# Adding the low-rank terms of gate and up by products on halves and quarters of the array's rows

## The chip, the cores and the metric

The kernel runs on one core of a Trainium2 chip. Its engines are TensorE (PE in the rows, its weight loads PEld), VectorE (DVE), ScalarE (ACT), GpSimd (POOL) and the sync queue (SP), which issues the transfers. The metric is the time of one execution on the device in microseconds, lower is better.

## What is computed

A transformer layer: an attention branch and a mixture of experts on the same normed input, both added to it, for 8 batches of 512 tokens (4096 tokens), 256 channels. The attention has 16 heads of 16 channels with a causal mask. What the change touches is the fused linear of the experts, for 8 experts with 8 masks each, rank 8, inner width 176:

```python
def _fused_linear(x, W, qa, qb, scale, w):
    out = x @ W.T
    a = jnp.einsum('th,krh->tkr', x, qa)
    b = jnp.einsum('tkr,khr->tkh', a, qb)
    mix = jnp.einsum('tkh,tk->th', b, w)
    return out + scale[None, :] * mix

def expert(muW, gW, gqa, gqb, gs, uW, uqa, uqb, us, dW, dqa, dqb, ds, w):
    xe = x + w @ muW.T
    gate = jax.nn.silu(_fused_linear(xe, gW, gqa, gqb, gs, w))
    up = _fused_linear(xe, uW, uqa, uqb, us, w)
    return _fused_linear(gate * up, dW, dqa, dqb, ds, w)
```

`gate`, `up` and their low-rank terms are sums of products in fp32r. To keep the precision of fp32 the kernel writes each factor as a high part (rounded to fp32r) and a low part (the rest) and adds three products: high by high, low by high, high by low (`three_passes`, lines 84 to 86).

## The kernel before

Three phases follow each other: `project` (norm, q, k, v, router logits) and `route_and_share` (softmax and top 6, the shared expert) up to about 285 us of the trace; `experts`, which runs all experts and, woven into them, the whole attention, up to 1440 us; and `project_out`. The order of every engine's work is written out by hand; engines meet by semaphores.

`experts` walks 64 steps: expert e = 0 to 7, tile t = 0 to 7 of 512 tokens, n = 8e + t. `walk` unrolls the first and the last expert and loops over the other six in pairs. In step n TensorE does, in this order (`step` on TensorE, from line 1420): the 18 products of `from_x` into the banks gu 0 (gate, inner rows 0 to 127), gu 1 (up, the same rows) and gu 2 (the last 48 rows of both, gate in its rows 0 to 63 and up in 64 to 127); `low_rank2`, 6 products, for the down projection of step n - 1; `from_low`, which adds the low-rank and mask terms of gate and up and ends the three sums (`gu_done`); half of the output of step n - 1 (`out`, 6 products); `low_rank`, 6 products and one for the mask, of step n + 1; the other half of `out`. Between them stand the products of the attention at fixed places ("x0b", "x1a", "x1b", "x2a", "x2b", "L2", "O0", "LR", "O1"): row scores (line 1382), whose maxima VectorE takes (1057), transposed scores (1397), which ScalarE exponentiates (1199, 1202) and GpSimd masks (1284), and in even steps the mixing (1416). Two steps are one group of four heads, called a quad. After the place O1 of an odd step VectorE splits the maxima in three parts (`split_max`, lines 1065 to 1071), and TensorE transposes them at "x1a" of the next step.

The low-rank part. `low_rank(n)` gives 128 rows: 64 of gate, 64 of up. VectorE weights them (`weight`, line 1014, into `low`). Then four tensors of 128 rows are made, each 512 tokens wide:

- `gate_pair`: rows 0 to 63 gate's high part, rows 64 to 127 gate's low part. `up_pair`: rows 64 to 127 up's high part, rows 0 to 63 up's low part. ScalarE rounds the high parts (`round_low`, 1174, two operations of 64 rows), GpSimd takes the rests (`rest_low`, 1258, two).
- `gate_cat` and `up_cat`: a copy of the high part (`copy_low`, ScalarE, 1179, two operations) beside a stack of the router's weights for the masks, 24 rows: high, low, high of 8 masks. `gate_cat` holds this stack twice, at rows 64 (for this step) and 96 (for the next one's `low_rank`), `up_cat` at row 0. Each comes by a transfer of 48 KB of its own (`load_cats`, 887 and 889, and `load_next_cat`, 883).

The weights hold the low-rank factors doubled (`S_HI(m)`, the same in rows 0 to 63 and 64 to 127), so that one product on all rows adds high by high and low by high of one side; `S_LO(m)` holds their low parts beside the stacked mask factors ("cat"). `from_low` is eight products, of which two use 96 rows.

The weights of expert e + 1 come during expert e in five pieces through two raw buffers: a load, a scaling for the second and third part (`scale_second` on GpSimd, `scale_third` on VectorE), a rounding on ScalarE (1163, places in `ROUND_AT`), and a subtraction for the low part (GpSimd, 1276, places in `SPLIT_AT`). Piece 2, the low-rank factors, is 512 columns wide and is subtracted by VectorE instead (`split_second`, 1041), in t = 5 behind the maximum at "x2a". The mask factors are multiplied by the first weights on TensorE at t = 1 (`stack`, 1405), rounded by ScalarE (`round_cat`) and finished by VectorE (`finish_cat`, 1034). For expert 0 all of this is done ahead of the first step.

The sync queue issues transfers in one order a step (from line 944): in even steps the transposed maxima, `keep_y` and `load_v`; in odd steps the queries and keys of a later quad; then the replicated router weights (`load_wrep`, 874; `load_srep`, 893), the stacks, and the pieces.

## Time and profile before

| | us |
|---|---|
| median of 3 runs | 1515.79 (1515.30 to 1517.21) |
| the profiled execution, its own time | 1515.03 |
| span of its instructions | 1513.3 |
| TensorE busy in the span | 1332.3 |
| VectorE, GpSimd, ScalarE busy | 1007.5, 734.5, 706.4 |

TensorE's mean granted clock is 0.957 of full speed. How to read a row of a timeline: start, length, engine, line of the kernel, operation, output <- inputs, shape, count; in brackets how long the engine had been idle before it and what ended that. A shape such as 64*128 is the part of the array used, rows by columns, and 128x512 what streams through it. The recorded end of a product is modelled and overlaps the next product's start. A weight load's record (PEld) stands ahead of its product and may overlap the product before.

### The profile page before, as it was taken

What the parts mean: (1) busy time and instruction counts of PE and PEld (TensorE: products, weight loads), DVE (VectorE), ACT (ScalarE), POOL (GpSimd) and SP (SyncE); (2) the same over time, 40 slices, a digit from 0 to 9 for tenths busy, and PEclk for the clock granted to TensorE, in tenths of its full rate; (3) what the DMA queues carried; (4) which work ended last, traced back from release to release, by engine and by line L of the source; (5) the groups of instructions that cost most, each with busy time, mean ns of one, the idle gap of its engine ahead of it and who ended that gap; (6) DMA issues with size and microseconds to landing.
All of it is one profiled execution on the core that took longest, in us unless ns stands there. A gap on an engine that the chain in (4) does not pass through costs nothing. (4 is left out here: it accounts for less than half of the span.)

```text
span 1513.3 us, 25349 instructions
## 1 busy us (share of the span) xinstructions
PE 1332.3 (88%) x6528; PEld 890.0 (59%) x6528; DVE 1007.5 (67%) x2360; ACT 706.4 (47%) x1186; POOL 734.5 (49%) x774
## 2 busy tenths in 40 slices
PE   6886999588999999999999999989999999999855
PEld 4664777255566656566566655555666566665533
DVE  6876778556766776677667766666777667676433
ACT  3555445244444545455454554444445455544411
POOL 1334222246555556565455556555555565555524
PEclk9998999699999999999999999999999999999977
DMA  5776222223223333232332333223332232222235
GB/s 178 214 201 191 64 64 77 78 73 92 81 72 96 104 81 86 88 98 82 88 89 80 90 101 91 80 74 90 103 88 72 90 101 86 79 83 62 70 115 200
DMA packets 106987, 149.56 MB, mean 99 GB/s; under 512 B 17441, under 2 KB 55457, under 8 KB 105697
## 3 DMA queue, kind: packets, MB, share of 16 engines
q1 hardware_dynamic: 105696, 143.80, 32.2%
q0 software_dynamic: 1152, 4.19, 0.7%
q8 instruction: 54, 0.88, 0.2%
q14 instruction: 85, 0.69, 0.2%
HBM read 109.40 MB, written 38.14 MB: 97 GB/s over the span
## 5 line engine op out<-in xcount | busy, mean ns | idle before, releaser
L1304 POOL TENSOR_TENSOR h<-h,scalar_rep 128x512 f32<-128x512 f32 (+1 forms) x128 | 165.1, 1290 | 469.8 <-DVE h L1116 415.7
L1199 ACT ACTIVATE prob<-score_ps 128x512 f32<-128x512 f32 x256 | 152.7, 596 | 426.9 <-PE score_ps L1397 425.3
L1057 DVE CUSTOM_DVE_ANT_0 max_ps<-max_ps,causal_bf 128x128 f32<-128x128 f32 (+3 forms) x411 | 209.7, 510 | 125.0 <-PE max_ps L1382 119.1
L84 PE MATMUL expert_gu<-x_hi,expert_w 128*128 128x512 f32 x384 | 191.0, 498 | 7.1 <-issue 7.1
L1382 PE MATMUL max_ps<-k_stack,q_stack 96*128 96x128 bf16 (+3 forms) x411 | 132.1, 321 | 65.6 <-DVE row_max L1057 62.4
L1264 POOL TENSOR_TENSOR eh_lo<-h,eh_hi 128x512 fp32r<-128x512 f32 (+1 forms) x128 | 161.2, 1280 | 15.5 <-ACT eh_hi L1155 12.5
L85 PE MATMUL expert_gu<-x_lo,expert_w 128*128 128x512 f32 x384 | 154.9, 403 | 0.0
L1382 PEld LDWEIGHTS max_ps<-k_stack,q_stack 96*128 96x128 bf16 x411 | 40.3, 98 | 193.8 <-DVE row_max L1057 122.1
L86 PE MATMUL expert_gu<-x_hi,expert_w 128*128 128x512 f32 x384 | 154.2, 402 | 0.0
L1397 PE MATMUL score_ps<-q_stack,k_stack 99*128 99x512 bf16 (+3 forms) x512 | 123.6, 302 | 4.7 <-ACT prob L1202 2.8
L84 PE MATMUL expert_out<-eh_hi,expert_w 128*128 128x512 f32 x256 | 110.6, 432 | 2.9 <-DVE eh_lo L1022 1.5
L86 PE MATMUL expert_out<-eh_hi,expert_w 128*128 128x512 f32 x256 | 100.1, 391 | 0.0
L85 PE MATMUL expert_out<-eh_lo,expert_w 128*128 128x512 f32 x256 | 100.1, 391 | 0.0
L1027 DVE TENSOR_TENSOR y<-expert_out,y 128x512 f32<-128x512 f32 x128 | 88.1, 688 | 15.0 <-PE expert_out L86 13.8
L1284 POOL TENSOR_SCALAR_AFFINE_SELECT prob<-prob 128x256 f32<-128x256 f32 x256 | 94.5, 400 | 0.0
L1258 POOL TENSOR_TENSOR gate_pair<-low,gate_pair 64x512 fp32r<-64x512 f32 x64 | 82.0, 1281 | 16.5 <-ACT gate_pair L1174 10.0
L84 PEld LDWEIGHTS expert_gu<-x_hi,expert_w 128*128 128x128 f32 x384 | 76.0, 198 | 23.5 <-issue 14.0
L1416 PE MATMUL y_ps<-prob,v_stack 128*32 128x512 f32 (+3 forms) x1024 | 86.5, 483 | 2.5 <-POOL prob L1284 2.5
L1258 POOL TENSOR_TENSOR up_pair<-low,up_pair 64x512 fp32r<-64x512 f32 x64 | 81.4, 1272 | 9.3 <-POOL gate_pair L1258 8.1
L86 PEld LDWEIGHTS expert_gu<-x_hi,expert_w 128*128 128x128 f32 x384 | 74.1, 193 | 17.6
L1057 DVE CUSTOM_DVE_ANT_0 score_ps<-score_ps,causal_bf 128x256 f32<-128x256 f32 (+1 forms) x39 | 18.0, 461 | 97.8 <-PE score_ps L1382 97.4
L1155 ACT ACTIVATE eh_hi<-h 128x512 fp32r<-128x512 f32 (+1 forms) x128 | 76.7, 622 | 10.3 <-issue 7.3
(193 smaller groups left out, 3200.1 us busy)
## 6 DMA issues: line engine op xcount, KB each, us to landing
soft_rep<-sw_scr SPq DMA_DIRECT2D x128, 128.0 KB
scalar_rep<-sw_scr SPq DMA_DIRECT2D x64, 256.0 KB, 3.6
qk_scr<-qk_split SPq DMA_DIRECT2D x64, 192.0 KB, 2.7
v_scr<-v_tok SPq DMA_DIRECT2D x8, 1024.0 KB, 3.9
v_stack<-v_scr SPq DMA_DIRECT2D x32, 256.0 KB, 3.2
y_scr<-low SPq DMA_DIRECT2D x32, 256.0 KB, 2.1
q_stack<-qk_scr SPq DMA_DIRECT2D x64, 96.0 KB
k_stack<-qk_scr SPq DMA_DIRECT2D x64, 96.0 KB
```

The source lines that it names most:

```text
L84: nc.tensor.matmul(out, w_hi, x_hi, start=start, stop=False)
L85: nc.tensor.matmul(out, w_hi, x_lo, start=False, stop=False)
L86: return nc.tensor.matmul(out, w_lo, x_hi, start=False, stop=stop)
L1027: nc.vector.tensor_tensor(v, out_ps[:], v, ALU.add).then_inc(added, 1)
L1057: nc.vector.tensor_tensor_reduce(out=bank[:, 0:wd], in0=bank[:, 0:wd], in1=g["causal_bf"][:, TT - wd:TT], scale=1.0, scalar=NEG, op0=ALU.a ...
L1199: nc.scalar.activation(o, s_ps[:], ACT.Exp, scale=SCALE).then_inc(exped, 1)
L1258: nc.gpsimd.tensor_tensor(pair[rest], low[hi], pair[hi].bitcast(F32), ALU.subtract).then_inc(low_ready, 1)
L1264: nc.gpsimd.tensor_tensor(h_lo[c][rows], h[c][rows], h_hi[c][rows].bitcast(F32), ALU.subtract).then_inc(h_ready, 1)
L1284: nc.gpsimd.affine_select(out=v, in_=v, compare_op=ALU.is_ge, fill=0.0, base=0, pattern=[[0, 2], [1, P]], channel_multiplier=-1).then_inc( ...
L1304: nc.gpsimd.tensor_tensor(h[c][rows], h[c][rows], srep[rows], ALU.mult).then_inc(scaled, 1)
L1382: nc.tensor.matmul(bank[:, 0:(blk + 1) * P], q_st[slot][0:KS, hd, blk * P:(blk + 1) * P], k_st[slot][0:KS, hd, 0:(blk + 1) * P], start=Tru ...
L1397: last = nc.tensor.matmul(s_ps[:, at:at + TT - i * P], k_st[slot][0:KM, hd, i * P:(i + 1) * P], q_st[slot][0:KM, hd, i * P:TT], start=True ...
```

## The change

- The two pairs become `low_hi` and `low_lo`: all 128 rows of `low` (gate above up) rounded by one operation, its rest by one subtraction. `copy_low` is gone.
- The four tensors' stacks become one tensor `cat` per step (two buffers), with the stack of 32 rows four times: a single transfer (`load_cat`), issued for step n + 1 within step n ahead of the queries' loads, for which the scratch holds a fourth part (one more write per tile in the routing stage).
- The low-rank factors are kept once (gate's in rows 0 to 63, up's in 64 to 127), so that piece 2 is 256 columns wide; GpSimd subtracts it (`SPLIT_AT[5]` is (2, 3)) and `split_second` is gone. The scales come in three transfers.
- `from_low` has twelve products: three for the masks, each on another 32 rows and into another bank; three passes for gate (rows 0 to 63, bank 0) and up (rows 64 to 127, bank 1) in turn; and three passes on all rows into bank 2. The mask product of `low_rank` uses rows 96 to 127.
- The zeroing of the stacks on GpSimd ahead of the first step falls away.

```diff
-WS = 4 * P
+WS = 2 * P
...
-                    for part, src in enumerate((sw_hi, sw_lo, sw_hi)):
+                    for part, src in enumerate((sw_hi, sw_lo, sw_hi, sw_hi)):
                         sp.dma_start(g["cat_scr"][:, part * K:(part + 1) * K, tokens(t)], src[s][:].bitcast(F32)).then_inc(kept[s], 16)
...
+        CAT_ROWS = [slice(32 * j, 32 * j + 32) for j in range(4)]
+        CAT_PARTS = list(zip(CAT_ROWS, (A, BB, CC, LOW)))
         ROUND_AT = [(), (0, 1), (), (), (2, 3), (), (4,), ()]
-        SPLIT_AT = [(), (), (0, 1), (), (), (3,), (), (4,)]
+        SPLIT_AT = [(), (), (0, 1), (), (), (2, 3), (), (4,)]
...
+                def load_cat(n, e, t):
+
+                    s = t % 2
+                    reached(sp, gu_done, 3 * n - 3)
+                    sp.dma_start(cat[s][:].bitcast(F32), stack_of(e, t)).then_inc(cat_in[s], 16)
...
-                    reached(sp, piece_split, NP * f + (0, 0, 1, 2, 4)[p])
+                    reached(sp, piece_split, NP * f + (0, 0, 1, 2, 3)[p])
...
                 def round_low(n):
                     act.wait_ge(weighted, n + 1)
-                    for pair, hi in ((gate_pair, GATE), (up_pair, UP)):
-                        nc.scalar.activation(pair[hi], low[hi], ACT.Copy).then_inc(low_rounded, 1)
+                    reached(act, gu_done, 3 * n)
+                    nc.scalar.activation(low_hi[:], low[:], ACT.Copy).then_inc(low_rounded, 1)
...
+                    reached(pool, gu_done, 3 * n)
+                    pool.wait_ge(low_rounded, n + 1)
+                    nc.gpsimd.tensor_tensor(low_lo[:], low[:], low_hi[:].bitcast(F32), ALU.subtract).then_inc(low_ready, 1)
...
+                def low_rank(n, e, t, ws):
+                    pe.wait_ge(cat_in[t % 2], 16 * (4 * e + t // 2) + 16)
                     reached(pe, weighted2, n - 1)
                     from_x(low_ps[:], LOW, t, ws)
...
+                    rows = CAT_ROWS[3]
+                    nc.tensor.matmul(low_ps[:], w[ws][rows, CATW], cat[t % 2][rows], start=False, stop=True).then_inc(low_done, 1)
+
+                def from_low(n, t, ws):
+
+                    for m in range(3):
+                        rows = CAT_ROWS[m]
+                        nc.tensor.matmul(gu_ps[m][:], w[ws][rows, CATW], cat[t % 2][rows], start=False, stop=False)
+                    pe.wait_ge(low_ready, n + 1)
+                    for weights, x, final in ((QB, low_hi, False), (QB, low_lo, False), (lo(QB), low_hi, True)):
+                        for m, rows in enumerate((GATE, UP)):
+                            last = nc.tensor.matmul(gu_ps[m][:], w[ws][rows, weights], x[rows], start=False, stop=final)
+                            if final:
+                                last.then_inc(gu_done, 1)
+                    three_passes(nc, gu_ps[2][:], w[ws][:, QB_THIRD], w[ws][:, lo(QB_THIRD)], low_hi[:], low_lo[:], False, True).then_inc(gu_done, 1)
```

TensorE at `from_low` of a step with even t, before (the transposed score of "L2" and the first output product stand around it; expert_gu0 to 2 are the banks, and the widths are those of the output, whatever the rows used):

```order
L1397 MATMUL score_ps<-q_stack0,k_stack0 128x512
L1348 MATMUL expert_gu0<-gate_pair,expert_w0 128x512
L1348 MATMUL expert_gu0<-gate_cat,expert_w0 128x512
L1348 MATMUL expert_gu2<-gate_cat,expert_w0 128x512
L1348 MATMUL expert_gu1<-up_cat,expert_w0 128x512
L1348 MATMUL expert_gu1<-up_pair,expert_w0 128x512
L1348 MATMUL expert_gu2<-gate_pair,expert_w0 128x512
L1348 MATMUL expert_gu2<-up_pair,expert_w0 128x512
L1348 MATMUL expert_gu2<-up_cat,expert_w0 128x512
L84 MATMUL expert_out<-eh_hi0,expert_w0 128x512
```

and after, from the first product behind the same score (line numbers are those of the changed kernel):

```order
L1313 MATMUL expert_gu0<-cat0,expert_w0 128x512
L1313 MATMUL expert_gu1<-cat0,expert_w0 128x512
L1313 MATMUL expert_gu2<-cat0,expert_w0 128x512
L1317 MATMUL expert_gu0<-low_hi,expert_w0 128x512
L1317 MATMUL expert_gu1<-low_hi,expert_w0 128x512
L1317 MATMUL expert_gu0<-low_lo,expert_w0 128x512
L1317 MATMUL expert_gu1<-low_lo,expert_w0 128x512
L1317 MATMUL expert_gu0<-low_hi,expert_w0 128x512
L1317 MATMUL expert_gu1<-low_hi,expert_w0 128x512
L85 MATMUL expert_gu2<-low_hi,expert_w0 128x512
L86 MATMUL expert_gu2<-low_lo,expert_w0 128x512
L87 MATMUL expert_gu2<-low_hi,expert_w0 128x512
```

Eight products have become twelve, and the sum of bank 0 now ends with the eighth of them instead of the second.

VectorE in the step t = 5 before, from the maximum at "x2a" to that at "x2b":

```order
L1057 ISA y_ps,row_max<-y_ps,causal_bf 128x256
L1057 ISA row_max 128x1
L1041 TENSOR_TENSOR expert_w<-piece_raw,expert_w 64x256 x2
L1057 ISA max_ps,row_max<-max_ps,causal_bf 128x384
L1057 ISA row_max 128x1
```

GpSimd in the same step after, where the subtraction now stands:

```order
L1256 AFFINE_SELECT prob<-prob 128x2x128 x3
L1248 TENSOR_TENSOR expert_w<-piece_raw,expert_w 128x256 [waits piece_rounded]
L1248 TENSOR_TENSOR expert_w<-piece_raw,expert_w 128x384 [waits piece_rounded]
L1276 TENSOR_TENSOR h<-h,scalar_rep 128x512 [waits srep_in,product]
L1276 TENSOR_TENSOR h<-h,scalar_rep 48x512 [waits product]
```

The subtraction of piece 2 has moved from VectorE's place between two maxima to GpSimd's, between the masks of the first pair and the product for the output's weight.

The sync queue in an even step (t = 2) before:

```order
L930 DMA v_stack<-v_scr 128x4x128
L874 DMA soft_rep1<-sw_scr 64x1x512 [waits weighted2]
L874 DMA soft_rep1<-sw_scr 64x1x512
L893 DMA scalar_rep<-sw_scr 128x512 [waits scaled]
L887 DMA up_cat<-cat_scr 24x512 [waits gu_done]
L889 DMA gate_cat<-cat_scr 24x512 [waits low_done]
L883 DMA gate_cat<-cat_scr 24x512
```

and after:

```order
L929 DMA v_stack<-v_scr 128x4x128
L886 DMA cat1<-cat_scr 128x1x512 [waits gu_done]
L875 DMA soft_rep1<-sw_scr 64x1x512 [waits weighted2]
L875 DMA soft_rep1<-sw_scr 64x1x512
L890 DMA scalar_rep<-sw_scr 128x512 [waits scaled]
```

The stack for the next step now goes out right behind `load_v`, and nothing stands behind the load of `scalar_rep`.

## Rows read from the trace of the kernel before

**Rows 1.** The page, part 1: busy us (share of the span) and instructions of an engine.

```profile
PE 1332.3 (88%) x6528; PEld 890.0 (59%) x6528; DVE 1007.5 (67%) x2360; ACT 706.4 (47%) x1186; POOL 734.5 (49%) x774
```

**Rows 2.** Stretches by step: us; busy us (instructions) by engine; granted clock, DMA share, GB/s.

```profile
583.00:601.40 18.40, 17.24 (x99) 11.09 (x100) 12.88 (x32) 7.48 (x14) 9.22 (x11) 1.00 0.31 82
...
479.10:498.90 19.80, 17.23 (x100) 11.07 (x99) 13.89 (x35) 9.45 (x18) 11.71 (x13) 1.00 0.27 79
618.10:639.20 21.10, 18.52 (x98) 11.50 (x98) 13.99 (x35) 9.37 (x18) 11.63 (x13) 0.92 0.24 76
```

**Rows 3.** TensorE's timeline in `from_low`: start us, us, what, count.

```profile
594.27 0.64 PE L1348 MATMUL expert_gu<-gate_cat,expert_w 96*128 96x512 f32 x2
...
595.90 0.39 PE L84 MATMUL expert_out<-eh_hi,expert_w 128*128 128x512 f32 x1
```

**Rows 4.** TensorE's timeline in the routing stage, around the 64-row products.

```profile
157.43 0.39 PE L86 MATMUL out_ps<-h_hi,sh_lo 128*128 128x512 f32 x1
157.75 1.10 PE L720 MATMUL flat_ps<-pick,dense_t 64*128 64x64 f32 x8
158.78 0.50 PE L84 MATMUL gu<-x_hi,sh_hi 128*128 x1
```

**Rows 5.** The weight loads (PEld) of the same stretch.

```profile
157.20 0.19 PEld L86 LDWEIGHTS out_ps<-h_hi,sh_lo 128*128 128x128 f32 x1
157.74 0.96 PEld L720 LDWEIGHTS flat_ps<-pick,dense_t 64*128 64x128 f32 x8 [0.36 <-issue]
158.78 0.19 PEld L84 LDWEIGHTS gu<-x_hi,sh_hi 128*128 128x128 f32 x1
```

**Rows 6.** TensorE's timeline around the mixing product, groups of 32 columns.

```profile
588.10 2.36 PE L1416 MATMUL y_ps<-prob,v_stack 128*32 128x512 f32 x32
590.39 0.50 PE L84 MATMUL expert_gu<-x_hi,expert_w 128*128 128x512 f32 x1
```

**Rows 7.** Groups of row scores: count, busy us, mean ns, idle before them and its releaser.

```profile
L1382 PE MATMUL max_ps<-k_stack,q_stack 96*128 96x512 bf16 x124 | 48.4, 390 | 15.8 <-DVE row_max L1057 12.8
...
L1382 PE MATMUL max_ps<-k_stack,q_stack 96*128 96x256 bf16 x31 | 9.4, 304 | 45.4 <-DVE row_max L1057 45.4
```

**Rows 8.** Timeline of all engines, end of an odd step and start of the next.

```profile
582.43 0.39 PE L86 MATMUL expert_out<-eh_hi,expert_w 128*128 128x512 f32 x1
...
582.93 0.39 PE L1382 MATMUL max_ps<-k_stack,q_stack 96*128 96x512 bf16 x1
...
584.66 1.27 POOL L1258 TENSOR_TENSOR gate_pair<-low,gate_pair 64x512 fp32r<-64x512 f32 x1 [0.25 <-POOL prob L1284]
...
584.72 1.25 DVE L1069 CAST row_max_parts<-row_max_rest 128x16 bf16<-128x16 f32 x1
...
586.70 0.28 PE L1382 MATMUL max_ps<-k_stack,q_stack 96*128 96x256 bf16 x1 [1.15 <-DVE row_max L1057]
```

**Rows 9.** The query on line L1069: ns min/median/max of its operations.

```profile
L1069 DVE CAST row_max_parts<-row_max_rest x32: 174/1240/1261, 303.7 to 1403.0; 128x16 bf16<-128x16 f32 x32
```

**Rows 10.** Timeline of all engines in a step t = 5.

```profile
675.15 0.39 PE L1397 MATMUL score_ps<-q_stack,k_stack 99*128 99x512 bf16 x1 [0.39 <-ACT prob L1202]
...
678.76 2.41 DVE L1041 TENSOR_TENSOR expert_w<-piece_raw,expert_w 64x256 fp32r<-64x256 f32 x2
...
681.92 0.39 PE L1382 MATMUL max_ps<-k_stack,q_stack 96*128 96x512 bf16 x1 [1.23 <-DVE row_max L1057]
```

**Rows 11.** Timeline of the sync queue and TensorE in an even step.

```profile
593.52 0.63 SPq L930 DMA_DIRECT2D v_stack<-v_scr  x1
...
597.47 0.48 PE L84 MATMUL low_ps<-x_hi,expert_w 128*128 128x512 f32 x1
```

**Rows 12.** The query on the tile scalar_rep: its 256 KB loads, issue to landing.

```profile
DMA to landing us min/median/max: 3.2/3.6/4.9
```

**Rows 13.** Timeline of the sync queue before the first step.

```profile
298.51 0.33 SPq L109 DMA_DIRECT2D piece_raw<-in_experts  x1
```

More of the change, by code:

```diff
@@ L787, in experts @@
         srep = sb("scalar_rep", [P, TT], F32)
-        gate_pair, up_pair = sb("gate_pair", [P, TT], F32R), sb("up_pair", [P, TT], F32R)
-        gate_cat, up_cat = sb("gate_cat", [P, TT], F32R), sb("up_cat", [P, TT], F32R)
+        low_hi, low_lo = sb("low_hi", [P, TT], F32R), sb("low_lo", [P, TT], F32R)
+        cat = [sb(f"cat{s}", [P, TT], F32R) for s in range(2)]
         low = sb("low", [P, TT], F32)
@@ L806, in experts @@
         wrep_in = [sem(f"wrep_in{s}") for s in range(2)]
-        srep_in, next_cat_in, gate_cat_in, up_cat_in = map(sem, "srep_in next_cat_in gate_cat_in up_cat_in".split())
-        zeroed = sem("zeroed")
-        low_done, weighted, low_rounded, low_copied, low_ready = map(
-            sem, "low_done weighted low_rounded low_copied low_ready".split())
+        srep_in = sem("srep_in")
+        cat_in = [sem(f"cat_in{s}") for s in range(2)]
+        low_done, weighted, low_rounded, low_ready = map(
+            sem, "low_done weighted low_rounded low_ready".split())
         gu_done, gated, opened, product, scaled, h_rounded, h_ready = map(
@@ L907, in load_scales @@
                 def load_scales(f, p):
-                    cols = slice(0, 3 * P) if p == 2 else slice(3 * P, 3 * P + C)
                     if p == 2:
                         sp.wait_ge(cat_mm, f + 1)
+                        for half in range(2):
+                            rows, cols = slice(half * 64, half * 64 + 64), slice(half * C, half * C + C)
+                            sp.dma_start(aux[rows], a["scales"][ds(f, 1), cols].to_broadcast([64, C])).then_inc(aux_in, 16)
                     else:
                         sp.wait_ge(piece_scaled, 2 * f + 1)
-                    sp.dma_start(aux[:, 0:cols.stop - cols.start], a["scales"][ds(f, 1), cols].to_broadcast([P, cols.stop - cols.start])).then_inc(aux_in, 16)
+                        sp.dma_start(aux[:], a["scales"][ds(f, 1), 2 * C:3 * C].to_broadcast([P, C])).then_inc(aux_in, 16)
                 def load_weights(f, t):
@@ L970, in step @@
                     refill = t % 2 == 1 and not (last and q >= NQ - 2)
+                    if more:
+                        load_cat(*following)
                     if refill:
@@ L978, in step @@
                         load_srep(*following)
-                        load_cats(n + 1, e, t + 1)
-                    if not (last and t >= B - 2):
-                        load_next_cat(e, t + 2)
                     if not last:
@@ L1096, in step @@
                     attend("x2a")
-                    if t == 5 and not last:
-                        split_second(e + 1, 1 - ws)
                     if t == 6 and not last:
@@ L1166, in round_cat @@
                     act.wait_ge(cat_mm, f + 1)
-                    for rows, dst, src in CAT_PARTS:
-                        last = nc.scalar.activation(w[ws][rows, dst], y_ps[rows, src], ACT.Copy)
+                    for rows, m in CAT_PARTS:
+                        last = nc.scalar.activation(w[ws][rows, CATW], y_ps[rows, m * P:(m + 1) * P], ACT.Copy)
                     last.then_inc(cat_rounded, 1)
@@ L1211, in step @@
                         round_h(n - 1, *HALVES[1])
-                    copy_low(n)
                     attend("x1b")
@@ L1447, in step @@
                         pe.wait_ge(cat_ready, 1)
-                        low_rank(0, 0, 0)
+                        low_rank(0, 0, 0, 0)
                     for m in range(3):
@@ L1465, in step @@
                     if t < B - 1:
-                        low_rank(n + 1, t + 1, ws)
+                        low_rank(n + 1, e, t + 1, ws)
                     elif not last:
@@ L1469, in step @@
                         pe.wait_ge(cat_ready, e + 2)
-                        low_rank(n + 1, 0, 1 - ws)
+                        low_rank(n + 1, e + 1, 0, 1 - ws)
                     attend("LR")
@@ L1689, in lay_out @@
     sign = z(P, 1)
-    sign[2 * K:3 * K] = sign[64 + 2 * K:64 + 3 * K] = sign[96 + 2 * K:96 + 3 * K] = -1.0
+    for j in range(4):
+        sign[32 * j + 2 * K:32 * j + 3 * K] = -1.0
     o["cat_sign"] = sign
```

120 lines of the change are left out of this document (32 added, 88 removed).

## The prediction, made before the changed kernel ran

> **What bounds the kernel now.** I read the page's busy shares first, then the same shares step by step, then TensorE's own timeline inside a step, and last the places where TensorE waits. The page has TensorE busy for 88% of the span and VectorE for 67% [rows 1]; inside the experts' loop TensorE is busy for 17.24 of 18.40 us in one step and 18.52 of 21.10 us in the worst one [rows 2]. So the time is TensorE's instruction stream plus a few waits, and 64 steps multiply whatever a step gains or loses. In the stream a 512-column product hands over to the next after 0.23 us: from the second product of the low-rank terms to the first of the output are seven products in 1.63 us, 0.233 each [rows 3]. The recorded length of 0.39 us is longer than that by a tail of 0.16 us that overlaps the next product; weight loads are hidden under the product before. The eight products of `from_low` therefore cost 1.86 us a step. TensorE's idle time that matters is before row scores, until VectorE has taken a maximum: 45.4 us over 31 of the 256-column form, 15.8 us over the 512-column form [rows 7].
>
> **The change, part by part.**
>
> *Number of products.* `from_low` goes from 8 products to 12: three on 32 rows each, then three pairs on 64 rows each, then three on all rows; `low_rank` keeps 7, its last now on 32 rows. If products on different rows run side by side, the 12 take 1 + 3 + 3 slots. No row of this trace shows row groups side by side. The nearest is the mixing product, which uses groups of 32 columns: 32 of them last 2.36 us together [rows 6], 0.07 us each although each streams up to 512 columns. I take the same for rows: the first slot 0.24 us, the next six 0.23, together 1.63 us, 0.23 us less than before. The other bound is no overlap at all, 12 x 0.232 = 2.78 us, 0.92 us more. The Trainium skill's "TensorE: Matmul & The Clock Gate" (Part 3, the measured speedups of packing) gives 3.07 times for four 32-row products of 512 columns; by it, four would take about 4 x 0.232 / 3.07 = 0.30 us, an estimate, so the first slot would cost some 0.06 us more and the whole run about 4 us more than I take.
>
> *Changing the array's division.* This term decides the sign. The routing stage has 64-row products between full ones. Full product L86 starts at 157.43; its successor could start at 157.66, but the load for the 64-row product starts only at 157.74 [rows 4, 5], after the array is empty, whereas a load in the stream starts 0.23 us ahead of its product (157.20 for 157.43). After the eight, the next load starts at 158.78 although their last end, less the 0.16 us tail, is 158.69; and that first full product lasts 0.50 us instead of 0.39, as 0.11 us of its load are exposed [rows 4]. So each change costs 0.08 to 0.10 us of an empty array plus 0.11 us of load, less the usual 0.015 us of hand-over: 0.19 us. The way out of the 32-column products shows the same: 0.50 us instead of 0.39 [rows 6]. The new step has five such changes (full to 32 rows, 32 to 64, 64 to full in `from_low`; to 32 rows and back in `low_rank`). That from 32 to 64 rows has no row of its own; I price it like the others. Bounds: nothing if row groups are only loaded separately, 0.19 us each. From the 64-row rows, which are nearest, I take 0.19.
>
> *TensorE's sum.* `from_low`: -0.23 + 3 x 0.19 = +0.34 us. `low_rank`: 2 x 0.19 = +0.38. Together +0.72 us, 64 steps: **+46 us**.
>
> *What of it is hidden.* Two waits shrink because TensorE arrives later. (a) At the end of odd steps the row score L1382 starts 0.50 us after the product before it instead of 0.23 [rows 8]: 0.27 us of wait, gone when `low_rank` and `from_low` have made TensorE 0.72 us later. VectorE, which works here without a pause, is only some 0.25 us later: its chain hangs on the sums of gate and up, which now end with the third pair, 1.35 us into `from_low`, where up's ended after five products, 1.16 us. 32 x 0.25 = -8 us. (b) The next step's second row score waits 1.15 us [rows 8]. VectorE's CAST there takes 1.25 us and ends when GpSimd's subtraction, 1.27 us long, ends; the shortest CAST took 174 ns, the median 1240 [rows 8, 9]. GpSimd's new single subtraction has the same length and starts about 0.25 us later, so VectorE is released 0.25 us later and TensorE comes 0.72 later: I take 0.5 us off in three steps of four. In the step t = 2, after `finish_cat`, VectorE's chain moves more and I take 0.25. Over 31 such turns -14 us. Bounds: nothing, and the full 0.72 us (-22).
>
> *VectorE and ScalarE.* `split_second` leaves VectorE: in t = 5 its two operations take 2.41 us and TensorE then waits 1.23 us at the row score [rows 10]. The wait goes in seven experts: -9 us. What replaces it is a 128x256 subtraction on GpSimd, at a place where GpSimd waits for VectorE's product; half of the 1.27 us of a 512-column one, and late for nothing. ScalarE loses one `round_low` operation and both `copy_low` ones a step; it isn't the bound, but in t = 5 a key score waits 0.39 us for its exponential [rows 10], 0.3 of which I take off in seven experts: -2 us. GpSimd's halved `rest_low` frees 1.27 us a step and, outside (b), hides behind TensorE: nothing.
>
> *Transfers.* Three loads of 48 KB a step become one of 256 KB. TensorE now waits for it ahead of `low_rank`. In even steps the sync queue reaches `load_cat` only behind `load_v`, issued 593.52 for 0.63 us, so at about 594.2 [rows 11]. A 256 KB load of the same kind lands 3.6 us after issue, at best 3.2, at worst 4.9 [rows 12]: 597.8. `low_rank` starts at 597.47 before [rows 11], 597.8 with the longer `from_low`. The two are level; I take 0.2 us of wait in each of 32 steps, **+6 us**, bounds 0 and 1.3 us each (+42). The fourth write of `cat_scr` in the routing stage adds a transfer of 128 KB beside work that TensorE bounds: under 1 us.
>
> *Before the first step.* TensorE's first expert product waits for GpSimd's split of the last piece, whose load is issued at 298.51 [rows 13], once VectorE's and GpSimd's splits are done. It now needs only the first three, with half as wide a second: issued some 2 us earlier, less the extra write: -1.5 us.
>
> Sum: 46 - 8 - 14 - 9 - 2 + 6 - 1.5 = +18 us (17.5). The profiled execution took 1515.03 us for a span of 1513.3; that gives 1532.5, and as it is 0.8 us under the median of 1515.79, **1533 us** against the median.
>
> **The rivals.**
> 1. *Changes of division cost nothing*, because a group's weights can be loaded while other rows still work. For it: the change is in rows only, and column groups among themselves hand over without a gap [rows 6]. Against: [rows 4, 5]. Then TensorE has -0.23 x 64 = -15 us, -9, -2 and -1.5 as above, and of the 0.23 us about a half is given back as wait in (b) (+7) and the load of `cat` is 6 us late: about 1501, **faster**. Between its price of 0 and mine of 0.19 the time goes from -14 to +17.5 us, so it decides from a price under about 0.09 us a change.
> 2. *The halves don't overlap*: the change then doesn't do what its words say. +1.49 in `from_low` and +0.38, 1.87 x 64 = +120, of which (a) and (b) hide about 33, less 12.5 from t = 5 and the start: 1515.8 + 74 = 1590.
> 3. *The load of `cat` is the new wait*: at 4.9 us to landing, 1.3 us more in 32 even steps, +36 over my sum with the 6 in it: 1569.
> 4. *The clock falls more often.* A step t = 2 took 19.80 us at a granted clock of 1.00 and 21.10 us at 0.92, a part of it at 1.2 instead of 2.4 GHz, after TensorE had stood still ahead of a row score [rows 2]. Emptier stretches could bring one such fall in each turn of two steps: 32 x 1.3 = +42, 1575. For it: five empty stretches a step; against: the longest waits shrink.
>
> **How the numbers follow.** Forecast 0.60; rival 1 0.14; rival 2 0.10; rival 3 0.08; rival 4 0.08. The forecast's own bounds ((b) between 0 and -22, the load between 0 and a few us, the skipped first slot, a change at 0.15 or 0.2 us) give 1514 to 1553. To leave out no more than 2 in 10 the range takes in rival 1 and just reaches rival 3: 1494 to 1570. A measurement of this kernel can tell some 0.2% (3 us) from no change. Below 1512.8: rival 1 (0.14) and a tail of the forecast (0.08), 0.22. Within: 0.09. Above 1518.8: the rest, 0.69.
>
> **What would show it.** In the changed profile: three 32-row products with starts a few hundredths apart, if they overlap, 0.23 apart if not; the two of each pair likewise. The first product after each change 0.4 us after the one before it rather than 0.23. `from_low` 2.2 us long, `low_rank` 0.4 longer. The wait of the 256-column row score near 31 us instead of 45.4. No VectorE operation of 2.41 us in t = 5. A wait for `cat` ahead of `low_rank` in even steps only. I'm wrong if changes are free (rival 1), if VectorE's delay follows TensorE's in full at (b), or if the clock falls more often.

## The result, and the profile after

| | us | ratio to before (95% interval) |
|---|---|---|
| kernel before, beside it | 1516.5 | 1 |
| changed kernel | 1741.6 (1733.6 to 1744.9) | 1.146 (1.143 to 1.149) |
| forecast | 1533 (1494 to 1570) | |

The change costs 225 us. I had said "slower" and 17 us. TensorE's share of the span fell from 88% to 83%, although it is busy for 112 us more. Part 1 of the page, beside [rows 1]:

```profile
PE 1444.3 (83%) x6784; PEld 898.6 (52%) x6784; DVE 1044.9 (60%) x2352; ACT 589.4 (34%) x1002; POOL 646.4 (37%) x704
```

Stretches by step as in [rows 2], of the changed kernel: t = 0, 1 and 2 of one expert. Columns: stretch, us; busy us and instructions of PE, PEld, DVE, ACT, POOL; granted clock; DMA share; GB/s.

```profile
638.00:663.50 25.50, 21.11 (x105) 11.85 (x104) 13.83 (x32) 5.50 (x10) 7.99 (x10) 0.87 0.32 97
663.50:680.40 16.90, 16.90 (x78) 10.32 (x77) 10.28 (x25) 7.54 (x14) 7.56 (x10) 1.00 0.21 65
680.40:707.70 27.30, 19.89 (x103) 11.25 (x103) 16.18 (x36) 7.48 (x16) 10.35 (x12) 0.87 0.26 79
```

In the odd step TensorE has no pause. From the second expert on odd steps last 16.07 us in the mean, against 16.04 before, less than I had expected. Nearly the whole loss is in even steps, 26.8 us in the mean against 19.4. The view of waits (who waits <- for whom: us, times, longest), of the changed kernel:

```profile
PE max_ps L1341 <- DVE row_max L1044: 101.8, 40, 5.5
...
PE low_ps L85 <- DMA cat<-cat_scr: 82.8, 32, 3.9
```

and of the kernel before, which has only the first of them:

```profile
PE max_ps L1382 <- DVE row_max L1057: 62.4, 49, 3.3
```

**The wait for `cat`** is 2.6 us in each of the 32 even steps; I had forecast 0.2. Timeline of the sync queue and TensorE in one:

```profile
566.08 0.62 SPq L929 DMA_DIRECT2D v_stack<-v_scr  x1
...
567.00 0.64 SPq L886 DMA_DIRECT2D cat<-cat_scr  x1
...
573.06 0.50 PE L85 MATMUL low_ps<-x_hi,expert_w 128*128 128x512 f32 x1 [2.48 <-DMA cat<-cat_scr]
```

The issue is about where I had put it, 0.9 us behind that of `v_stack` instead of 0.7. But the transfer needs 6 us to land (TensorE goes on at 573.06), not the 3.6 of [rows 12].

**The wait of the second row score** grew where I had it shrink. Timeline of VectorE, GpSimd and TensorE at the turn from an odd step to an even one, which answers to [rows 8]:

```profile
553.53 0.17 DVE L1052 TENSOR_SCALAR row_max_parts<-row_max 128x16 bf16<-128x16 f32 x1
...
553.60 1.28 POOL L1231 TENSOR_TENSOR low_lo<-low,low_hi 128x512 fp32r<-128x512 f32 x1 [0.25 <-POOL prob L1256]
...
553.74 1.18 DVE L1054 SCALAR_TENSOR_TENSOR row_max_rest<-row_max,row_max_parts 128x16 f32<-128x16 f32 x1
...
554.84 2.48 POOL L1236 TENSOR_TENSOR eh_lo<-h,eh_hi 128x512 fp32r<-128x512 f32 x2
554.95 1.19 DVE L1056 CAST row_max_parts<-row_max_rest 128x16 bf16<-128x16 f32 x1
556.17 1.18 DVE L1058 TENSOR_TENSOR row_max_parts<-row_max_rest,row_max_parts 128x16 bf16<-128x16 f32 x1
...
557.67 0.28 PE L1341 MATMUL max_ps<-k_stack,q_stack 96*128 96x256 bf16 x1 [3.13 <-DVE row_max L1044]
```

VectorE's operations on 16 columns, 0.17 us long when alone, end one by one when a subtraction of GpSimd ends: three are held up instead of the one of [rows 8, 9]. Two things differ from the kernel before, whose rows are these:

```profile
584.30 0.17 DVE L1065 TENSOR_SCALAR row_max_parts<-row_max 128x16 bf16<-128x16 f32 x1
...
586.10 1.26 POOL L1258 TENSOR_TENSOR up_pair<-low,up_pair 64x512 fp32r<-64x512 f32 x1 [0.16 <-POOL gate_pair L1258]
587.55 1.28 POOL L1264 TENSOR_TENSOR eh_lo<-h,eh_hi 128x512 fp32r<-128x512 f32 x1 [0.19 <-POOL up_pair L1258]
```

First, GpSimd paused between its subtractions there, because each waited for the one ahead; now, with `rest_low` in one operation, `rest_h` follows without a pause. Second, GpSimd's first subtraction began 0.36 us behind VectorE's first small operation (584.66 in [rows 8], 584.30 here) and met the third; now it begins 0.07 us behind it (553.60, 553.53) and meets the second. The medians of the 32 turns are 0.36 and 0.08 us.

**The clock.** The page has a mean granted clock of 0.911, before 0.957. The step from 680.4 in stretches of 1.5 us:

```profile
683.40:684.90 1.50, 0.00 (x0) 0.00 (x0) 1.43 (x3) 0.30 (x1) 1.50 (x2) 0.99 0.29 83
684.90:686.40 1.50, 0.00 (x0) 0.00 (x0) 1.47 (x2) 0.00 (x0) 1.50 (x2) 0.50 0.00 0
...
690.90:692.40 1.50, 1.50 (x16) 0.43 (x12) 0.00 (x0) 0.00 (x0) 0.00 (x0) 0.73 0.00 0
692.40:693.90 1.50, 1.50 (x25) 0.82 (x13) 0.00 (x0) 0.00 (x0) 0.00 (x0) 1.00 0.00 0
```

TensorE stands still at the row score until 687.5, the granted clock falls to 0.50 (1.2 GHz) on the way, and products behind it still run at that level, until it is back at 2.4 GHz by 692.4. Over the whole run the mixing product of 512 columns takes 992 ns in the mean, 707 before.

**TensorE's own products** are as forecast. Its timeline in `from_low`, beside [rows 3]:

```profile
544.41 0.38 PE L1356 MATMUL score_ps<-q_stack,k_stack 99*128 99x384 bf16 x2
544.72 0.50 PE L1313 MATMUL expert_gu<-cat,expert_w 32*128 32x512 f32 x3
545.15 0.50 PE L1317 MATMUL expert_gu<-low_hi,expert_w 64*128 64x512 f32 x2
545.50 0.39 PE L1317 MATMUL expert_gu<-low_lo,expert_w 64*128 64x512 f32 x2
545.73 0.40 PE L1317 MATMUL expert_gu<-low_hi,expert_w 64*128 64x512 f32 x2
546.05 0.50 PE L85 MATMUL expert_gu<-low_hi,expert_w 128*128 128x512 f32 x1
...
546.86 0.39 PE L85 MATMUL expert_out<-eh_hi,expert_w 128*128 128x512 f32 x1
```

Three products on 32 rows are over after 0.50 us, two on 64 rows after 0.39 to 0.50: they run side by side. All of `from_low` takes 2.14 us, from 544.72 to 546.86. Seven slots of 0.233 us are 1.63, so its three changes of division cost 0.51 us, 0.17 each.

### The profile page after: what moved, and what is told of

Read it like the earlier page. It is cut to its first block and busy times, and to the rows that moved or that the text cites. A ratio compares the mean times of both kernels' runs of the same rounds, so it can differ in the third digit from the quotient of the medians.

```text
span 1743.1 us, 25190 instructions
## 1 busy us (share of the span) xinstructions
PE 1444.3 (83%) x6784; PEld 898.6 (52%) x6784; DVE 1044.9 (60%) x2352; ACT 589.4 (34%) x1002; POOL 646.4 (37%) x704
## 5 line engine op out<-in xcount | busy, mean ns | idle before, releaser
L1341 PE MATMUL max_ps<-k_stack,q_stack 96*128 96x128 bf16 (+3 forms) x411 | 138.7, 337 | 101.9 <-DVE row_max L1044 101.8
L85 PE MATMUL expert_gu<-x_hi,expert_w 128*128 128x512 f32 x384 | 198.7, 518 | 7.3 <-issue 7.3
L86 PE MATMUL expert_gu<-x_lo,expert_w 128*128 128x512 f32 x384 | 160.3, 417 | 0.0
L87 PE MATMUL expert_gu<-x_hi,expert_w 128*128 128x512 f32 x384 | 159.4, 415 | 0.0
L85 PE MATMUL low_ps<-x_hi,expert_w 128*128 128x512 f32 x128 | 60.1, 469 | 86.6 <-DMA cat<-cat_scr 82.8
L1231 POOL TENSOR_TENSOR low_lo<-low,low_hi 128x512 fp32r<-128x512 f32 x64 | 82.2, 1285 | 132.0 <-ACT low_hi L1157 125.5
L1356 PE MATMUL score_ps<-q_stack,k_stack 99*128 99x512 bf16 (+3 forms) x512 | 129.4, 315 | 0.2
L85 PE MATMUL expert_out<-eh_hi,expert_w 128*128 128x512 f32 x256 | 117.5, 459 | 2.8 <-DVE eh_lo L1017 1.5
L1375 PE MATMUL y_ps<-prob,v_stack 128*32 128x512 f32 (+3 forms) x1024 | 108.0, 575 | 2.5 <-POOL prob L1256 2.5
L1009 DVE TENSOR_TENSOR low<-low_ps,soft_rep 128x512 f32<-128x512 f32 x64 | 44.3, 692 | 106.0 <-PE low_ps L1307 105.0
L87 PE MATMUL expert_out<-eh_hi,expert_w 128*128 128x512 f32 x256 | 104.9, 410 | 0.0
L85 PEld LDWEIGHTS expert_gu<-x_hi,expert_w 128*128 128x128 f32 x384 | 78.8, 205 | 25.3 <-issue 16.3
L87 PEld LDWEIGHTS expert_gu<-x_hi,expert_w 128*128 128x128 f32 x384 | 77.5, 202 | 19.0
```

What stands on the lines that cost most here:

```text
L85: nc.tensor.matmul(out, w_hi, x_hi, start=start, stop=False)
L86: nc.tensor.matmul(out, w_hi, x_lo, start=False, stop=False)
L87: return nc.tensor.matmul(out, w_lo, x_hi, start=False, stop=stop)
L1341: nc.tensor.matmul(bank[:, 0:(blk + 1) * P], q_st[slot][0:KS, hd, blk * P:(blk + 1) * P], k_st[slot][0:KS, hd, 0:(blk + 1) * P], start=Tru ...
L1356: last = nc.tensor.matmul(s_ps[:, at:at + TT - i * P], k_st[slot][0:KM, hd, i * P:(i + 1) * P], q_st[slot][0:KM, hd, i * P:TT], start=True ...
L1375: last = nc.tensor.matmul(y_ps[32 * hd:32 * hd + 32, i * P:TT], v_st[:, i, 32 * hd:32 * hd + 32], prob[:, hd, P_OFF[i]:P_OFF[i] + TT - i * ...
```

## The experiments

The theory: 225 us = TensorE's own term as forecast + a late `cat` + VectorE held up by GpSimd + the clock that these two waits pull down. Rivals: TensorE's products are dearer than their timeline shows, or pull the clock down themselves; the waits only show that TensorE is early, and others follow if they go. Medians; each ratio is to the kernel before, run beside.

| kernel | us | ratio (95% interval) | clock of its profiled run |
|---|---|---|---|
| changed | 1741.6 | 1.146 (1.143 to 1.149) | 0.911 |
| cat_before_v | 1694.4 | 1.114 (1.108 to 1.120) | 0.920 |
| cat_in_four | 1644.7 | 1.082 (1.076 to 1.087) | 0.928 |
| pool_behind | 1630.3 | 1.075 (1.071 to 1.080) | 0.927 |
| cat_first | 1626.0 | 1.072 (1.069 to 1.075) | 0.930 |
| cat_first_gap | 1588.2 | 1.050 (1.047 to 1.053) | 0.938 |
| same_rows | 1568.0 | 1.033 (1.029 to 1.037) | 0.964 |
| both_moved | 1492.4 | 0.985 (0.982 to 0.988) | 0.965 |
| low_rank_all_rows | 1475.5 | 0.972 (0.969 to 0.976) | 0.971 |
| before_pool_behind | 1468.8 | 0.970 (0.967 to 0.973) | 0.966 |
| before_split_moved | 1460.6 | 0.961 (0.958 to 0.964) | 0.963 |
| before_finish_later | 1453.8 | 0.957 (0.953 to 0.961) | 0.966 |

### The two waits, one by one and together

cat_first, the load of `cat` ahead of the queue's waits:

```diff
                     following = (n + 1, e, t + 1) if t < B - 1 else (n + 1, e + 1, 0)
+                    if more:
+                        load_cat(*following)
                     if t % 2 == 0:
                         sp.wait_ge(m_copied, quad + 1)
...
-                    if more:
-                        load_cat(*following)
                     if refill:
                         fetch_pair(0)
```

> The changed kernel with one edit: the sync queue issues the load of cat as the first thing of a step, ahead of its waits for m_copied and y_copied, so in even steps it goes out several us earlier. If the wait for cat ahead of low_rank (82.8 us in 32 even steps) is a cost of its own, it goes: 1741 - 83 = 1658 us. If it also feeds the falls of TensorE's clock, more goes: 1610 to 1650. Rival (the load is slow wherever it is issued, or TensorE is late anyway and waits for something else there): over 1720. In the profile the wait PE low_ps <- DMA cat is gone.

pool_behind, GpSimd's subtraction behind VectorE's small operations:

```diff
                             pool.wait_ge(masked, 8 * (4 * e + t // 2) + 8)
+                            if not (last and t // 2 == NQ - 1):
+                                wait_first(pool, passed, m_part, 4 * (4 * e + t // 2) + 8)
                         rest_low(n + 1)
```

> The changed kernel with one edit: at the end of odd steps GpSimd waits for the last part of split_max before rest_low, so that no subtraction of GpSimd lies beside VectorE's four small operations. If the growth of the second row score's wait (max_ps <- row_max, 62.4 us before the change, 101.8 after) comes from three VectorE operations held up by 1.0 us each, the operations take 0.17 us, the wait falls below that of the kernel before (under 40 us), and the time falls by 32 x 2.5 to 3 us = 80 to 95 us, to 1645 to 1660; with fewer clock falls lower. Rival (VectorE is late for another reason, its chain from gate and up): the operations get short and the time stays within 20 us of 1741.

both_moved has both edits.

> The changed kernel with the load of cat first in its step and GpSimd behind split_max. If the two waits and the clock falls that follow them are all that went beyond the prediction, what is left is TensorE's own +46 us less the savings and less the held-up operation that the kernel before has too: 1480 to 1535 us, granted clock of the span 0.95 or more. If TensorE's new products themselves (partly empty array, five changes of division) pull the clock down, the clock stays near 0.91 and the time over 1580.

before_pool_behind is the kernel before with the edit of pool_behind.

> The kernel before with the same one wait of GpSimd for split_max ahead of rest_low at the end of odd steps. Its CAST L1069 takes 1.25 us beside GpSimd's subtraction; freed of it, 0.17. If that is what the second row score waits for (1.15 us), 31 x 1.1 = 34 us go: 1482 us, less if clock falls go with it. Rival (TensorE then waits for something else, or the delayed rest_low makes from_low late): 1505 or more.

Measured: -116 us for the earlier load, -111 for the later subtraction (more than the 80 to 95 expected for the wait alone), and -249 for both, to 1492.4. That is inside the band expected, and 1.5% below the kernel before. The kernel before gains 48 us by the same wait of GpSimd, more than the 34 expected: TensorE's waits for row scores fall by 33.7 us (62.4 to 28.7), and its products keep it busy for 10 us less (1322.2 instead of 1332.3). The page and the view of waits of both_moved, in which no wait for `cat` is left:

```profile
PE 1356.2 (91%) x6784; PEld 866.8 (58%) x6784; DVE 958.1 (64%) x2352; ACT 589.7 (40%) x1002; POOL 649.8 (44%) x704
...
PE max_ps L1343 <- DVE row_max L1044: 23.0, 37, 1.6
```

Its steps t = 0 and t = 2 of an expert:

```profile
583.20:601.27 18.07, 17.83 (x104) 10.65 (x104) 11.94 (x32) 5.48 (x10) 8.00 (x10) 1.00 0.31 90
...
618.20:637.67 19.47, 17.90 (x104) 10.69 (x104) 13.17 (x36) 7.48 (x16) 10.46 (x12) 1.00 0.28 84
```

and the end of an odd step, with the four small operations short, of which the first and the last are shown, and the subtraction behind them:

```profile
584.63 0.17 DVE L1052 TENSOR_SCALAR row_max_parts<-row_max 128x16 bf16<-128x16 f32 x1
...
585.26 0.17 DVE L1058 TENSOR_TENSOR row_max_parts<-row_max_rest,row_max_parts 128x16 bf16<-128x16 f32 x1
...
585.76 1.27 POOL L1231 TENSOR_TENSOR low_lo<-low,low_hi 128x512 fp32r<-128x512 f32 x1 [1.15 <-DVE row_max_parts L1058]
...
585.95 0.28 PE L1343 MATMUL max_ps<-k_stack,q_stack 96*128 96x256 bf16 x1 [0.22 <-DVE row_max L1044]
```

So the waits are the cause, and nothing as large stood behind them. The rival that the new products pull the clock down falls: with these same products it is 0.965, above the 0.957 of the kernel before.

**What a wait costs.** Each edit takes away more time than wait. With `cat` the only large wait (pool_behind, 78.1 us) the kernel is 138 us slower than with neither; with the row score's (cat_first, 105.4 us against 23.0) it is 134 us slower. In the kernel before, 33.7 us of wait less gave 48. The two edits of the load below, cat_before_v and cat_in_four, give 1.3 us of time for each of wait. So a microsecond of wait at these places costs 1.3 to 1.8 us.

What goes beyond the wait is in TensorE's own products. The changed kernel and both_moved have the same 6784 of them, and they keep TensorE busy for 1444.3 and 1356.2 us, 88 less. With the 162 us of waits (82.8 + 101.8 - 23.0) that is 250, and the two profiled spans, 1743.1 and 1491.7, differ by 251. The granted clock rose from 0.911 to 0.965 with it, and the mixing product of 512 columns fell from 992 to 638 ns. The mean clocks alone give more: 1743.1 x (1 - 0.911) = 155 us against 1491.7 x (1 - 0.965) = 52, an estimate of 103, since they also count stretches in which TensorE stands still at the lower level, as at 684.90.

### Why `cat` is late

cat_before_v: the same wait ahead of the load, but no transfer.

```diff
                             wait_first(sp, passed, y_copied, quad)
+                            load_cat(*following)
                             if t == 0:
...
-                    if more:
+                    if more and (t % 2 == 1 or first):
                         load_cat(*following)
```

> The changed kernel; in even steps the load of cat is issued behind the same wait for y_copied as now, but ahead of the store of y_scr and the load of v_stack, so 1.5 us earlier and with no other transfer ahead of it. If the late landing (6 us after issue) comes from the transfers ahead of it and beside it, it lands within 3.5 us and the wait of TensorE (2.6 us) goes nearly away: 1626 to 1640 us, as in cat_first. If this load is slow in itself, only the 1.5 us of the issue are won: 1741 - 32 x 1.5 = 1693 us, or 1680 with fewer clock falls.

Measured 1694, as the rival had it (1693), though in part by luck: the load is issued some 1.5 us earlier, behind the same event, but the wait falls by 1.1 us a step only, from 82.8 to 46.5 us in all, and the clock makes up the rest. The load is slow wherever it stands. What stands behind it in the queue now lands late in its place. DMA issues (tile, queue, KB each, median us to landing) of the changed kernel, then of cat_before_v:

```profile
v_stack<-v_scr SPq DMA_DIRECT2D x32, 256.0 KB, 3.2
y_scr<-low SPq DMA_DIRECT2D x32, 256.0 KB, 2.1
```

```profile
v_stack<-v_scr SPq DMA_DIRECT2D x32, 256.0 KB, 6.5
y_scr<-low SPq DMA_DIRECT2D x32, 256.0 KB, 6.1
```

All three are 256 KB, so it isn't the size. Timeline of the sync queue of cat_before_v, and stretches of the same time with the DMA share in the last column but one:

```profile
564.79 0.64 SPq L886 DMA_DIRECT2D cat<-cat_scr  x1
565.62 0.34 SPq L932 DMA_DIRECT2D y_scr<-low  x1
```

```profile
566.00:567.00 1.00, 1.00 (x9) 0.52 (x9) 0.95 (x3) 0.98 (x2) 0.00 (x0) 1.00 0.60 199
...
568.00:568.50 0.50, 0.50 (x4) 0.41 (x3) 0.43 (x1) 0.34 (x1) 0.00 (x0) 1.00 0.29 74
568.50:569.00 0.50, 0.50 (x4) 0.41 (x3) 0.47 (x2) 0.26 (x1) 0.00 (x0) 1.00 0.17 41
```

At first, with the store and the next load under way as well, 0.60 of the transfer engines are busy; later, with `cat` still on its way, 0.29 and 0.17. The load's outermost dimension is the four copies (`broadcast_to([4, CROWS, TT])`). The Trainium skill's "DMA: Bandwidth & Descriptors" (Rules for kernel authors) says that an outermost dimension below 16, such as a leading broadcast of c copies, confines a transfer to at most c engines. By that rule 4 of 16, a share of 0.25; the 0.29 and 0.17 lie on both sides of it, and the next kernel tests it.

cat_in_four, four loads with 32 rows outermost, at the old place:

```diff
-                    sp.dma_start(cat[s][:].bitcast(F32), stack_of(e, t)).then_inc(cat_in[s], 16)
+                    for rows in CAT_ROWS:
+                        sp.dma_start(cat[s][rows].bitcast(F32), stack_of(e, t)).then_inc(cat_in[s], 16)
```

with `stack_of` without its broadcast, and TensorE waiting for 64 where it waited for 16.

> The changed kernel, whose load of cat is split into four loads of 32 rows, at the same place of the queue. The one load has 4 as its outermost dimension (the copies), and in cat_before_v the share of busy DMA engines was 0.14 to 0.32 while it ran alone, against 0.60 to 0.97 in the store of y_scr, of the same 256 KB. If the four copies keep only a few of the 16 engines busy, four loads with 32 as outermost dimension spread over all: issued over 1.4 us rather than 0.64, landed some 2.4 us earlier, the wait for cat falls from 82.8 us to under 20, and the time to 1630 to 1660 us as in cat_first. If the load is slow for its repeated rows in DRAM or for the load of soft_rep beside it, it stays above 1715.

Measured 1645, as expected. The wait is nearly gone, although the four issues take 1.7 us rather than 0.64:

```profile
PE low_ps L85 <- DMA cat<-cat_scr: 9.0, 15, 1.5
```

The same bytes from the same rows at the same place: what was slow was the form of the one load, not the number of bytes, its neighbours or the repeated rows. The edit changes the outermost dimension and the number of transfers at once, and no run here parts the two; that the single 256 KB load of `v_stack`, with 128 rows outermost, lands in 3.2 us speaks for the dimension.

### How GpSimd holds VectorE up

pool_gap: a wait for its own result, as the kernel before had.

```diff
                     nc.gpsimd.tensor_tensor(low_lo[:], low[:], low_hi[:].bitcast(F32), ALU.subtract).then_inc(low_ready, 1)
+                    pool.wait_ge(low_ready, n + 1)
```

> The changed kernel with one edit: after rest_low GpSimd waits for its own result before rest_h, as the kernel before did between its two halves, where it left some 0.16 us between two subtractions. If the number of VectorE operations held up depends on GpSimd's subtractions following without a gap, one of the three held-up operations gets through, the wait of the second row score falls from 3.1 us by about 1.1 us and the time by 35 to 50 us, to 1690 to 1705. If only GpSimd's busy time counts, nothing changes: over 1730.

In its timeline two operations are held up instead of three; the CAST slips through the gap, 0.07 us between the end of `low_lo` (562.37 + 1.28) and 563.72:

```profile
562.49 1.18 DVE L1054 SCALAR_TENSOR_TENSOR row_max_rest<-row_max,row_max_parts 128x16 f32<-128x16 f32 x1
...
563.71 0.17 DVE L1056 CAST row_max_parts<-row_max_rest 128x16 bf16<-128x16 f32 x1
563.72 2.50 POOL L1237 TENSOR_TENSOR eh_lo<-h,eh_hi 128x512 fp32r<-128x512 f32 x2
563.92 1.12 DVE L1058 TENSOR_TENSOR row_max_parts<-row_max_rest,row_max_parts 128x16 bf16<-128x16 f32 x1
```

The wait falls from 101.8 to 81.4 us, but its time can't be read: the four runs took 1700.6, 1726.9, 1729.9 and 1735.6 us, the lowest inside the band expected and the others above it, so it has no row in the table. cat_first_gap is the steadier cat_first with the same line.

> cat_first (1626 us) with the gap of pool_gap, since pool_gap's own time scattered too much to be read. In pool_gap the wait max_ps <- row_max fell by 20 us (101.8 to 81.4) and one of the three held-up operations got through. Here the same should take 20 us of wait and, with the clock, 25 to 40 us of time: 1586 to 1601. If the gap is worth nothing in time: over 1615.

Measured 1588, 38 us less than cat_first (34 by the ratios), with a wait of 82.9 us instead of 105.4:

```profile
PE max_ps L1342 <- DVE row_max L1044: 82.9, 42, 4.7
```

So the gap counts, and not GpSimd's busy time, which is 651.0 us against 648.1. It isn't all: with the gap two operations are still held up, where the kernel before had one. By the rows the second is due to the subtraction's start, now 0.07 us behind VectorE's first small operation; no run tried that apart. The Trainium skill's "SBUF — State Buffer" (Who interferes with whom) names the rule: a VectorE instruction with two SBUF inputs, or a copy, cast or `tensor_scalar` in a two-port mode, meets GpSimd's reads on a shared port pair, and the later one is blocked until the first ends. The rows agree: held up are operations of VectorE that read SBUF alone, while L1105, which reads one operand from PSUM, begins 0.61 us into GpSimd's product with scalar_rep and still takes 0.68 us (changed kernel):

```profile
570.50 1.27 POOL L1276 TENSOR_TENSOR h<-h,scalar_rep 128x512 f32<-128x512 f32 x1 [13.19 <-DVE h L1101]
...
571.11 0.68 DVE L1105 SCALAR_TENSOR_TENSOR h<-h,expert_gu 48x512 f32<-48x512 f32 x1
```

### TensorE's own term

low_rank_all_rows: both_moved, with `low_rank`'s last product on all rows and so two changes of division fewer.

```diff
-                    nc.tensor.matmul(low_ps[:], w[ws][rows, CATW], cat[t % 2][rows], start=False, stop=True).then_inc(low_done, 1)
+                    nc.tensor.matmul(low_ps[:], w[ws][:, CATW], cat[t % 2][:], start=False, stop=True).then_inc(low_done, 1)
```

> both_moved (1492.4 us), with low_rank's last product on all 128 rows instead of the last 32, so that its sum takes in the other three blocks as well (the output is another one). The number of products is the same; two of the five changes of division a step are gone. By the prediction's price, 0.19 us a change, 64 x 0.38 = 24 us go: 1468 us. If the changes are free, or hidden behind VectorE, the time stays: 1488 to 1495.

Measured 1475.5, 17 us less (19 by the ratios). Forecast 24. The trace of both_moved has `low_rank`, from its first product to the row score behind it, at 2.01 us, the kernel before at 1.72: two changes cost 0.29 us, 0.15 each. They may be cheaper because the row score behind loads its weights in 0.10 us rather than 0.19; that wasn't tried apart.

same_rows: both_moved, with all three 32-row products on rows 0 to 31 and both of a pair on rows 0 to 63.

```diff
-                        rows = CAT_ROWS[m]
+                        rows = CAT_ROWS[0]
...
-                        for m, rows in enumerate((GATE, UP)):
+                        for m, rows in enumerate((GATE, GATE)):
```

> both_moved, with from_low's three 32-row products all on rows 0 to 31 and both products of each 64-row pair on rows 0 to 63 (the output is another one). Changes of division and counts are the same; nothing can run side by side. If side by side is worth what I took, 2 + 3 hand-overs of 0.23 us come back in each step: 5 x 0.23 x 64 = 74 us, 1566 us, less 10 to 15 that hide in waits. If the products did not overlap in effect, or TensorE had slack there: under 1510.

Measured 1568, 76 us more: all of the 74 worked out, of which I had expected 10 to 15 to hide in waits. Its timeline of `from_low`:

```profile
574.32 0.96 PE L1315 MATMUL expert_gu<-cat,expert_w 32*128 32x512 f32 x3
575.21 0.73 PE L1319 MATMUL expert_gu<-low_hi,expert_w 64*128 64x512 f32 x2
...
576.80 0.51 PE L85 MATMUL expert_gu<-low_hi,expert_w 128*128 128x512 f32 x1
```

2.48 us from the first row to the last, where both_moved needs 1.32: five slots of 0.23 us. Side by side is real, on halves and on quarters.

### A better kernel

Two edits on top of before_pool_behind. before_split_moved gives `split_second` to GpSimd, in t = 5 ahead of its other subtraction, with waits that keep GpSimd's own operations apart:

```diff
+                        if t == 5:
+                            pool.wait_ge(masked, 8 * (4 * e + 2) + 4)
+                            split_second(e + 1, 1 - ws)
                         for p in SPLIT_AT[t]:
```

> before_pool_behind (1468.8 us), with split_second on GpSimd instead of VectorE. The two waits of step t = 5 (row score 1.39 us, key score 0.57 us) should go in seven experts: -9 to -12 us, 1458 us. Rival (GpSimd's two operations hold up the product of scalar_rep or rest_h, or VectorE has another hold-up there): 1465 to 1472.

Measured 1460.6, 8 us less (14 by the ratios), where 9 to 12 were expected; the row scores' waits fell from 28.7 to 18.3 us, but the key score of t = 5 still waits for its exponential (2.7 us over seven). before_finish_later moves `finish_cat`:

```diff
                         nc.vector.tensor_copy(m_t[:], m_turned_out).then_inc(m_copied, 1)
+                    if t == 2 and not last:
+                        finish_cat(e + 1, 1 - ws)
                     attend("x1b")
...
-                    if t == 1 and not last:
-                        finish_cat(e + 1, 1 - ws)
```

> before_split_moved (1460.6 us), with VectorE's finish_cat moved from the end of step t = 1, where it stands ahead of split_max, into step t = 2 behind the copy of row_max_t, where VectorE has an idle stretch of 0.57 us. The second row score of t = 2 waits 1.73 us rather than 0.25; of that some 1.1 us should go in seven experts, and one or two clock falls with it: 1450 to 1454 us. If mix, which needs cat_ready, waits instead: 1459 to 1464.

Measured 1453.8, 7 us less: the row scores' waits fell from 18.3 to 8.0 us, and `mix` now waits 6.1 us for `cat_ready`, so both the theory and its rival had a part. (By the ratios it is 6 us.) This is the fastest kernel found, 4.3% faster than the one before, and it has none of the row-divided products. With the changed kernel's products the lowest were 1492 and, with `low_rank`'s last on all rows, 1475.

## Why the prediction was wrong

The direction was right and the size was not. By the prediction's steps:

- **Number of products, changes of division: right, a little dear.** Overlap as taken. In place of +0.34 and +0.38 us a step the same stretches of both_moved measure +0.31 (2.44 against 2.13, from the key scores ahead to the first output product) and +0.29. TensorE's term is 64 x 0.60 = +38 us, not +46. With the (a) of the prediction (-8) that leaves +30; between before_split_moved and both_moved, neither of which has the two large waits, lie 32 us (36 by the ratios). So this half of the argument held.
- **(a)**: in odd steps TensorE's extra 0.6 us shows as 0.15 us of step length (15.91 against 15.76 in that pair of kernels); in even steps as 0.71 us (18.76 against 18.06). Better hidden in the odd ones than I said.
- **(b), the second row score: this step failed.** I forecast that the one held-up CAST stays one, only 0.25 us later, and took 14 us off. Three were held up, the wait grew by 39 us and pulled the clock with it. I had seen the CAST end with GpSimd's subtraction [rows 8, 9] and asked how long the new subtraction is and when it starts, but not what GpSimd does right behind it. Pricing GpSimd's halved `rest_low` at nothing was the same error: a faster engine filled the pauses through which VectorE had passed. The start was off too: I moved both engines by the same 0.25 us, but measured from the step's first product VectorE's first small operation comes 0.26 us later (median 1.55 us instead of 1.29) and GpSimd's subtraction doesn't move (1.62, before 1.64), so it meets VectorE one operation earlier.
- **The load of `cat`: this step failed.** The issue time was right, the landing not: I took 3.6 us from another 256 KB load [rows 12], whose outermost dimension is 128 rows. The size agreed, the shape didn't. Rival 3 named this wait with 1.3 us; it was 2.6.
- **The clock.** Rival 4 had the mechanism ([rows 2] showed it), but counted "the longest waits shrink" against it and priced it at 42 us; by the mean clocks 65 us were lost before (1513.3 x 0.043) and 155 after, and TensorE's products took 88 us more with the two waits than without them. As a rival it stood beside the others; in truth it comes on top of each wait.
- **`split_second`, ScalarE**: -9 us forecast for the first, 8 (14 by the ratios) measured by moving it alone. ScalarE's -2 wasn't tried apart, but TensorE's waits for exponentials in t = 5, 2.8 us before, are gone from the view of waits.
- **Before the first step: this small term came out the other way.** The load of the last piece is issued 1.5 us earlier, as forecast (297.00 instead of 298.51), but GpSimd's subtraction of it begins at 304.50 instead of 302.46, and TensorE's first `low_rank` at 305.55 instead of 303.51: +2.0 us instead of -1.5. What holds it is open.

The range failed for the same reason: its upper end added one rival at a time, while two waits and the clock came together.

## What to carry to other kernels

When an operation becomes shorter or merges with another, ask what its engine does right behind it, and who passed through the pause. Price a transfer by a row with the same outermost dimension, not only with the same size. Where TensorE's clock follows its pauses, price a new wait at its length times what the clock adds, here 1.3 to 1.8, and let waits add up in the range.

## What I had not expected of the hardware

- A 256 KB load whose access begins with 4 copies took 6 us to land, and transfers behind it in the queue took 6.1 and 6.5 us instead of 2.1 and 3.2. As four loads of 32 rows it cost more to issue (1.7 us) and was there some 2 us earlier.
- VectorE's operations of 0.17 us last 1.18 to 1.19 us, one for each of GpSimd's subtractions that follow without a pause; a pause of 0.07 us in pool_gap, 0.16 us in the kernel before, let one through.
- A change of the array's division costs 0.15 to 0.18 us; three products on 32 rows run in the time of one.
